# Delta attention on one core: rates, values and output projection issued in parts between runs of small products, and GpSimd's decays placed elsewhere

**Trace summary.** The page is one execution under the profiler, slowest core; times in us unless marked ns, Lnnn a source line. Parts: engine busy times, 40 slices in busy tenths (PEclk is TensorE's granted clock), DMA queues, the critical chain, the costliest instruction groups (busy, mean ns, idle before and its releaser), DMA issues. The chain is left out here.

```text
span 3719.0 us, 141826 instructions
## 1 busy us (share of the span) xinstructions
PE 3255.9 (88%) x62854; PEld 2466.6 (66%) x62854; DVE 2569.9 (69%) x5676; ACT 1383.9 (37%) x3203; POOL 951.1 (26%) x1051
## 2 busy tenths in 40 slices
PE   7775999997799999998999999989999999848888
PEld 4564999996566666766676676666666766535555
DVE  6873111111788788878887887778878888828887
ACT  2221222222345444444444444445444444421111
POOL 2343222221222322232222223222322232211110
PEclk9886999998899999999999999999999999979998
DMA  2116666673000000000000000000000000010000
GB/s 68 53 49 223 182 187 188 185 250 90 8 8 7 12 8 8 10 10 8 7 10 9 8 7 10 9 8 7 11 9 8 8 12 6 5 46 16 23 23 13
DMA packets 98174, 168.17 MB, mean 45 GB/s; under 512 B 15400, under 2 KB 71976, under 8 KB 97312
## 3 DMA queue, kind: packets, MB, share of 16 engines
q1 hardware_dynamic: 76976, 136.07, 11.0%
q0 software_dynamic: 19440, 21.97, 4.2%
q10 hardware_dynamic: 1152, 1.06, 0.1%
HBM read 118.86 MB, written 38.09 MB: 42 GB/s over the span
## 5 line engine op out<-in xcount | busy, mean ns | idle before, releaser
L1066 POOL TENSOR_TENSOR da_M<-da_M,da_decay 128x512 f32<-128x512 f32 x256 | 269.4, 1075 | 732.5 <-DVE da_prev_end L1178 408.6
L1373 ACT COPY da_Ub<-da_U 32x256 f32<-32x256 f32 x1024 | 412.1, 402 | 17.1
L1203 DVE TENSOR_TENSOR da_eGn<-da_eGn,da_z 128x30 f32<-128x30 f32 (+14 forms) x960 | 352.1, 367 | 32.9
L1202 DVE TENSOR_TENSOR da_z<-da_eGn 128x30 f32<-128x30 f32 (+14 forms) x960 | 344.2, 359 | 27.6
L1668 PE MATMUL da_C<-da_Ub,da_Km 128*64 128x256 f32 x2048 | 298.9, 411 | 3.8 <-issue 1.6
L840 PEld LDWEIGHTS le_ps_qkv<-le_scr,le_up 128*128 128x128 f32 x2272 | 265.9, 193 | 4.8 <-ACT le_scr L670 1.8
L840 PE MATMUL le_ps_qkv<-le_scr,le_up 128*128 128x128 f32 x2272 | 267.9, 277 | 1.2 <-ACT le_scr L670 1.2
L1499 PE MATMUL da_unit<-early_buffer,da_xnT 128*128 128x512 f32 x512 | 259.2, 630 | 5.5 <-ACT da_xnT L1319 2.3
L1506 PE MATMUL da_unit<-da_xnT,early_buffer 128*128 128x128 f32 x2048 | 247.1, 277 | 9.9 <-ACT da_eGn L1358 9.9
L1506 PEld LDWEIGHTS da_unit<-da_xnT,early_buffer 128*128 128x128 f32 x2048 | 238.2, 192 | 19.0 <-ACT da_eGn L1358 17.4
L1226 DVE TENSOR_TENSOR da_M<-da_C,da_M 128x512 f32<-128x512 f32 x256 | 176.2, 688 | 72.5 <-PE da_C L1668 68.6
(11 more groups left out here) (299 smaller groups left out, 7057.1 us busy)
## 6 DMA issues: line engine op xcount, KB each, us to landing
le_up<-in_upT SPq DMA_DIRECT2D x71, 1024.0 KB, 5.1
le_scr<-moe_slots SPq DMA_DIRECT2D x71, 129.0 KB, 4.3
le_down<-in_downT SPq DMA_DIRECT2D x8, 1024.0 KB, 12.1
early_buffer<-in_x SPq DMA_DIRECT2D x16, 256.0 KB, 4.0
moe_acc<-le_y SPq DMA_DIRECT2D x32, 128.0 KB, 2.3
da_x<-moe_acc SPq DMA_DIRECT2D x128, 32.0 KB, 1.8
stream<-da_xz SPq DMA_DIRECT2D x128, 32.0 KB, 1.6
stream<-da_y POOLq DMA_DIRECT2D x128, 32.0 KB, 3.0
```

What stands on the lines that cost most here:

```text
L1066: ins = nc.gpsimd.tensor_tensor(st_, st_, decay[:, par, rec, 2 * g:2 * g + 2].rearrange("p a b -> p (a b)").unsqueeze(2).to_broadcast([P, ...
L1202: c.link(tt(t, Xm[:, s + 1:C, s:s + 1].to_broadcast([P, below, s]), Xm[:, s:s + 1, 0:s].to_broadcast([P, below, s]), ALU.mult))
L1203: c.link(tt(Xm[:, s + 1:C, 0:s], Xm[:, s + 1:C, 0:s], t, ALU.add))
L1373: ins = nc.scalar.copy(Ub[rows_of(b), :, :, b, :], U[rows_of(b), rec])
```

**Timings so far.**

| | before |
|---|---|
| median of 3 runs | 3720.13 us (3717.05 to 3722.45) |
| profiled execution, its span | 3720.78 us, 3719.0 us |
| PE, PEld, DVE busy | 3255.9 (88%), 2466.6 (66%), 2569.9 us (69%) |
| ACT, POOL busy | 1383.9 (37%), 951.1 us (26%) |
| 2100 to 2300 us: PE, DVE, POOL busy | 184.72, 165.13, 55.89 us |
| the same stretch, granted clock | 0.97 |

**Task.**

```python
B, T, DM, H, DH = (4, 1024, 256, 16, 64)     # T as the inputs have it
q, k, v = xn @ Wq.T, xn @ Wk.T, xn @ Wv.T     # each 16 heads of 64
alpha = sigmoid(xn @ Wa.T + ba); aR = sigmoid(xn @ WaR.T + baR)
beta = sigmoid(xn @ Wb.T + bb);  gamma = sigmoid(xn @ Wg.T + bg)
def step(carry, inp):
    S, R = carry
    kn = k_t / maximum(norm(k_t), 1e-12)
    pred = einsum('bhji,bhj->bhi', S, kn)
    r = clip(v_t - pred, -1.0, 1.0)
    S = a_t[..., None] * S
    kp = einsum('bhd,bhde->bhe', kn, S)
    S = S + b_t[..., None, None] * kn[..., None] * (v_t - kp)[..., None, :]
    o = einsum('bhji,bhj->bhi', S, q_t)
    R = aR_t[..., None] * R
    kpR = einsum('bhd,bhde->bhe', kn, R)
    R = R + g_t[..., None, None] * kn[..., None] * (r - kpR)[..., None, :]
    o = o + einsum('bhji,bhj->bhi', R, q_t)
    return (S, R), o
out = os @ Wo.T + residual
```

**Change tried.** TensorE's order: the output projection of chunk i-1 goes from between the two halves of the queries to between the gram products and the third group's calls, in four parts of two products; each 512-column product of the rates and of the first half of the values is issued in two parts, with small products between them; the gates and the norms of the keys move up. The norms of the keys are computed by sequence, 32 products with 32-column weights in place of 8 with 128-column weights. The banks of `unit` are shared out anew: the last gram group no longer uses bank 0. VectorE issues its products, its gram outputs and the steps of its solve at other places in the same period. GpSimd's decays of groups 0 and 1 move ahead of the sending of the outputs and wait for VectorE's third set of products, the decay of group 2 waits for the end of the triangular solve. ScalarE's order follows. The diff is cut to its core; ScalarE's period, the turned keys and TensorE's waits that follow the new banks are left out.

```diff
-        RATE_BANK = (0, 2, 1, 2)
+        RATE_BANK = (0, 2, 0, 0)
         GROWN = ((0, 1, 2), (2, 1, 0))
-        OUT_BANK = (2, 0, 0, 0)
-        BANKS, GRAMS = ((1, 2), (0, 1), (1, 2), (0, 1)), (2, 3, 0, 1)
+        OUT_BANK = (2, 2, 2, 0)
+        KEY_BANK = (1, 0, 2, 0)
+        BANKS, GRAMS = ((1, 2), (0, 1), (1, 2), (1, 2)), (2, 3, 0, 1)
...
+                if prepare:
+                    need(pool, prod_ready, (i + 1) * 4 + 3)
+                    rescale(i + 1, 1 - par, 0)
+                    rescale(i + 1, 1 - par, 1)
                 if put:
                     put_out(i - 1)
                 if prepare:
-                    for g in range(3):
-                        rescale(i + 1, 1 - par, g)
                     scaled_values(i + 1, 1 - par, 0)
                     scaled_values(i + 1, 1 - par, 1)
+                    need(pool, tt_ready, i + 2)
+                    rescale(i + 1, 1 - par, 2)
...
+                if half == 0:
+                    need(dve, rows_read, n)
...
+                if prepare:
+                    norms_of_keys(n)
                 if state:
                     clipped(i, par, 0)
-                if prepare:
-                    norms_of_keys(n)
-                if state:
                     update(i, 0, 0)
                 if norm:
                     norm_last(i + 2)
                 if prepare:
                     gates(n)
+                    products(n, pn, 1, 1)
                 if state:
                     state_rows(i, 1)
                     update(i, 0, 1)
                 if prepare:
-                    products(n, pn, 1, 1)
+                    products(n, pn, 0, 0)
+                    gram_out(n, pn, 2)
+                if state:
+                    clipped(i, par, 1)
                 if norm:
                     add_bias(i + 2, 0)
                 if prepare:
-                    gram_out(n, pn, 2)
-                if state:
-                    clipped(i, par, 1)
+                    products(n, pn, 1, 0)
+                if state:
                     update(i, 1, 0)
-                if prepare:
-                    products(n, pn, 0, 0)
-                    products(n, pn, 1, 0)
-                if state:
-                    state_rows(i, 2)
...
                     state_rows(i, 3)
+                if prepare:
+                    substitute(7, 9)
+                if state:
                     update(i, 2, 1)
-                if norm:
-                    add_bias(i + 2, 2)
-                if prepare:
-                    substitute(6, 11)
+                if prepare:
+                    substitute(9, 12)
                 if state:
                     clipped(i, par, 3)
                 if norm:
                     add_bias(i + 2, 3)
-                if prepare:
-                    substitute(11, 14)
                 if state:
                     update(i, 3, 0)
                 if prepare:
-                    substitute(14, 20)
+                    substitute(12, C - 1)
+                    triangle_out(n)
                 if state:
                     update(i, 3, 1)
-                if prepare:
-                    substitute(20, C - 1)
-                    triangle_out(n)
...
+                if put:
+                    result(i - 1)
...
+            def rates(n, par, u, kk):
+                if kk == 0 and u == 0:
                     need(pe, xT_ready, n + 1)
                     need(pe, g_ready, (n - 1) * 6 + 6)
-                elif u == 1:
+                elif kk == 0 and u == 1:
                     need(pe, gram_done, once(n - 1, 0))
-                elif u == 2:
-                    need(pe, gram_done, once(n - 1, 3))
-                else:
-                    need(pe, a_ready, n * 4 + 2)
-                    need(pe, km_ready, once(n - 1, 0))
+                elif kk == 0:
+                    need(pe, a_ready, n * 4 + (1, 3)[u - 2])
+                    need(pe, gram_done, once(n - 1, 1))
+                    need(pe, out_ready, n - 2)
                 bank, cols = un[:, RATE_BANK[u]], slice((u % 2) * 512, (u % 2 + 1) * 512)
-                for kk in range(KD):
-                    ins = mm(bank, xnT[:, par, kk, :], wx[:, kk, u // 2, cols], start=(kk == 0), stop=(kk == KD - 1))
-                ins.then_inc(a_psum, 1)
+                ins = mm(bank, xnT[:, par, kk, :], wx[:, kk, u // 2, cols], start=(kk == 0), stop=(kk == KD - 1))
+                if kk == KD - 1:
+                    ins.then_inc(a_psum, 1)
...
-            def norms_of_keys(n):
-                need(pe, q_ready, n * 2 + 1)
-                need(pe, k_ready, n * 2 + 2)
-                for hp in range(NHP):
-                    ins = mm(un[:, 1, 2 * hp:2 * hp + 2], sq[:, hp, :], sel[:], start=True, stop=True)
-                ins.then_inc(n_psum, 1)
+            def norms_of_keys(n, half):
+                if half == 0:
+                    need(pe, q_ready, n * 2 + 1)
+                    need(pe, k_ready, n * 2 + 2)
+                for hp in range(half * HB, (half + 1) * HB):
+                    for b in range(B):
+                        ins = mm(un[rows_of(b), 1, 2 * hp:2 * hp + 2], sq[:, hp, rows_of(b)], sel[:], start=True, stop=True)
+                if half == 1:
+                    ins.then_inc(n_psum, 1)
...
+                    ins = mm(po[rw, q_, 1, j], FRof(par, hp)[f, 1, rw], M[f, 1, hp, b, :], start=False, stop=False, skip_group_check=True)
+                if g == 1:
+                    ins.then_inc(rows_read, 1)
 
             def solve(i, g, rec):
...
+            def result(i, part):
+                if part == 0:
+                    need(pe, oT_ready, (i + 1) * NG)
+                    if exists(i + 2):
+                        need(pe, gram_done, once(i + 2, 1))
+                    elif exists(i + 1):
+                        need(pe, km_ready, once(i + 1, 3))
+                for hp in (2 * part, 2 * part + 1):
                     ins = mm(un[:, 0, 0:D], oT[:, hp, :], wo[:, hp, :], start=(hp == 0), stop=(hp == NHP - 1))
-                ins.then_inc(out_psum, 1)
+                if part == 3:
+                    ins.then_inc(out_psum, 1)
 
             def period(i, par):
...
-                if put:
-                    result(i - 1)
-                if prepare:
                     queries(n, pn, 1)
                 if state:
                     solve(i, 0, 0)
+                if prepare:
+                    gates(n, pn)
+                    norms_of_keys(n, 0)
+                if state:
                     state_outputs(i, par, 0)
+                if prepare:
+                    norms_of_keys(n, 1)
+                if state:
                     inner_predicted(i, par, 0)
-                if prepare:
-                    norms_of_keys(n)
-                if state:
                     state_update(i, 0, 0)
                 if prepare:
-                    gates(n, pn)
...
-                if norm:
-                    turn_x(i + 2)
-                if state:
                     state_update(i, 0, 1)
                     state_predicted(i, par, 1)
+                    state_outputs(i, par, 1)
+                if norm:
+                    rates(i + 2, par, 0, 0)
+                if state:
                     solve(i, 1, 0)
-                    state_outputs(i, par, 1)
-                if norm:
-                    rates(i + 2, par, 0)
+                if norm:
+                    rates(i + 2, par, 0, 1)
                 if prepare:
                     gram(n, pn, 2)
                 if state:
                     inner_predicted(i, par, 1)
                     state_update(i, 1, 0)
                 if norm:
-                    rates(i + 2, par, 1)
+                    rates(i + 2, par, 1, 0)
                 if state:
                     solve(i, 1, 1)
                     inner_outputs(i, par, 1, 0)
+                if norm:
+                    rates(i + 2, par, 1, 1)
                 if prepare:
                     gram(n, pn, 3)
                 if state:
                     inner_outputs(i, par, 1, 1)
+                    state_update(i, 1, 1)
                     state_rows(i, par, 2)
-                    state_update(i, 1, 1)
+                if put:
+                    result(i - 1, 0)
+                if prepare:
+                    gram(n, pn, 0)
+                if put:
+                    result(i - 1, 1)
+                if state:
                     state_predicted(i, par, 2)
+                if prepare:
+                    gram(n, pn, 1)
+                if put:
+                    result(i - 1, 2)
+                if state:
                     solve(i, 2, 0)
                     state_outputs(i, par, 2)
-                if prepare:
-                    gram(n, pn, 0)
+                if put:
+                    result(i - 1, 3)
                 if state:
                     inner_predicted(i, par, 2)
-                if prepare:
-                    gram(n, pn, 1)
-                if state:
```

(171 more changed lines are left out.)

6 lines of the change are left out of this document (removed).

**Effect.** The kernel now needs 3.2% less time.

The changed kernel took 3597.74 us (median of 4 runs, 3594.37 to 3606.49), the kernel before beside it 3719.56 us: a ratio of 0.9676, 95% interval 0.9657 to 0.9695, so 122 us less. The profiled execution spans 3594.6 us.

What follows compares the result with a forecast made beforehand. TensorE was taken to bound the kernel, busy some nine tenths of the time in the delta attention. Pauses and norms less the first-solve loss gave about 2.2 us in each of 31 periods, 68 us: 3652 us, range 3596 to 3714.

Steps and rivals of the forecast that it cites:

- The pauses at issue, 1.5 to 2 us a period: TensorE's idle time at issue inside runs of small products; the moved projection and halved rates should recover 1.5 to 2 us a period.
- the two largest lines: TensorE lines with the most idle time at issue, 18.4 and 13.5 us, together 2.3 us a period.
- the halved rates: Rates' products issued in two parts; with the projection among the gram products, to take up most pauses, 1.5 to 2 us a period.
- The norms of the keys, 0.4 to 0.8 us less: TensorE's norms as 64 small instructions: about 1.1 us instead of 1.95, 0.8 us less, of which half may be lost.
- The half that more instructions were to take back: On TensorE, the norms' extra instructions may take back half of the 0.8 us gained.
- The loss at the first solve, 0.3 us a period: TensorE's next first solve comes up to 3.62 us earlier and waits for VectorE; VectorE's reordering should leave 0.3 us lost a period.
- The full 3.62 us: Strongest contrary case: TensorE waits it all at the first solve, costing 1.6 us a period, about 3770 us; slower had 0.14.
- GpSimd's decays, counted as nothing: GpSimd's decays at other moments may ease VectorE; counted as nothing in the sum.

**Why the prediction was right in direction and too small in size.**

The forecast was 3652 us, 68 us less, with 3596 to 3714 us as its range; measured were 3597.7 us, 122 us less. The sign held. That the time lies inside the range, by under 2 us, is luck: the kernel came out 0.28% apart, some 10 us, in two comparisons.

The main cause is the one that the forecast named: TensorE's order, with large work set inside runs of small products, so that its instructions come in time. TensorE's instructions come in blocks of 16,384 bytes, which hold some 127 products with their loads. In the kernel before, TensorE paused 93 times between 1400 and 2900 us without waiting for a semaphore, and every one of these pauses ended 1.2 to 1.6 us behind the landing of such a block. They came to 84.7 us, and to 26.8 us in the changed kernel. With the projection alone put back in one piece between the queries, all else as changed, they were 75.4 us again, and the kernel took 0.9791 of the time before, against 0.9676 and 0.9704 for the whole change. With the rates and values undivided as well it took 0.9861. So the order of the large work holds 1.6 to 1.9 of the 3.0 to 3.2%, about 60 to 70 us: the projection's place 0.9 to 1.2, the division of rates and values 0.7.

**The pauses at issue, 1.5 to 2 us a period, were sized too small.** From one projection to the next went 73.5 us before and 69.6 us after, as the mean of twenty periods, so the pauses went from 4.2 to 1.2 us a period, a gain of 2.9 us. The forecast started from the two largest lines, 2.3 us a period, and left out of the sum the smaller lines, 1.9 us. It also read the pauses as places; they are a spacing. In the kernel before, 127 products or a multiple lay between one pause and the next, so a projection spread over four places reaches more blocks than one moved whole. The forecast counted the halved rates among the causes here, and that is not shown: with the projection back, undividing the rates and values raised not the pauses (75.4 us divided, 66.9 us undivided) but TensorE's waits for other engines, from 46.5 to 78.5 us. The division with the projection spread was not tried by itself.

**The norms of the keys, 0.4 to 0.8 us less, held in size.** Their busy time went from 64.3 to 30.4 us, 1.06 us for each of 32 chunks. With the wide form put back, the kernel took 0.9743 of the time before, so the narrow form is worth 0.4 to 0.7%, at most 0.8 us a period. The half that more instructions were to take back did not show: the pauses were 26.9 us with the wide form and 26.8 us with the narrow one. Part of the gain is the clock (below), which the forecast did not have.

**The loss at the first solve, 0.3 us a period, was sized too small**, and the danger was rightly seen. The waits of TensorE for VectorE's first rows of the states rose from 5.9 to 22.5 us in the 1500 us, 0.3 to 1.0 us a period, and all waits for other engines from 31.7 to 51.6 us, about 0.8 us a period more. The full 3.62 us that the projection had taken just before the first solve did not come on top: VectorE's solve ended early enough to leave 1.09 us in the period around 2234 us.

**GpSimd's decays, counted as nothing, were the step that failed.** They are what makes the rest pay. With GpSimd's order of before under the new order of the others, the kernel took 3778.16 us, 1.0119 of the time before: the later projection held up the sending of the outputs, and the decays behind it fell on VectorE's solve, where one step of 30 columns took 3.99 us against 0.19 us, and TensorE waited 100.9 us for VectorE in the 1500 us, in place of 22.5 us. GpSimd's new order alone, in the kernel before, brought 0.4%. So the forecast's sum was not off by this term, but its mechanism was: the later projection had a price of some 160 us that the move of the decays took away. Of VectorE's 1920 operations of the solve, 66 ran beside a decay before, 153 with GpSimd's order of before in the changed kernel, and none after. In the changed kernel the decays run mostly while VectorE reads PSUM, and little lengthens. Timeline of GpSimd and then of VectorE there:

```profile
2233.49 2.04 POOL L1067 TENSOR_TENSOR da_M<-da_M,da_decay 128x512 f32<-128x512 f32 x2 [13.68 <-DVE da_TT L1215]
...
2259.61 4.09 POOL L1067 TENSOR_TENSOR da_M<-da_M,da_decay 128x512 f32<-128x512 f32 x4 [10.58 <-issue]
```

```profile
2233.27 0.66 DVE L1233 TENSOR_TENSOR da_M<-da_C,da_M 128x512 f32<-128x512 f32 x1
2233.85 0.40 DVE L1220 TENSOR_TENSOR da_W<-da_A,da_v 128x256 f32<-128x256 f32 x1
...
2234.95 1.13 DVE L1175 TENSOR_TENSOR da_FSh<-da_eG,da_KT 128x512 f32<-128x512 f32 x1
...
2260.49 0.43 DVE L1220 TENSOR_TENSOR da_W<-da_A,da_v 128x256 f32<-128x256 f32 x1 [1.01 <-PE da_A L1619]
2260.83 0.68 DVE L1233 TENSOR_TENSOR da_M<-da_C,da_M 128x512 f32<-128x512 f32 x1
2262.58 0.82 DVE L1194 TENSOR_TENSOR da_gm<-da_unit,da_mask 128x640 f32<-128x640 f32 x1 [1.07 <-PE da_unit L1587]
```

The operations that read PSUM (`da_A`, `da_C` or `da_unit`) keep 0.40 to 0.82 us. The one at 2234.95 us, with both inputs in SBUF, takes 1.13 us, and 0.69 us where it is at its shortest, and it ends only after the decay beside it. The Trainium skill, "SBUF — State Buffer", section "SBUF: two separate sides", says that VectorE operations with two SBUF inputs and GpSimd operations that read SBUF take the pair of ports that they share as an exclusive lock, for a whole instruction. The trace fits that: beside the four decays of 5.17 us, with GpSimd's order of before, only two operations of the solve got through, the first of them 3.99 us long, and the second ended 0.08 us behind the last decay. Whether the first stood still or ran slowly can't be read from its length.

**The granted clock was not in the sum.** It was 0.97 from 1400 to 2900 us before and 0.99 after: by the trace's clock records TensorE ran at half clock, the 1.2 GHz level, for 99 us of that stretch before and for 41 us after (55 us in a second profile of the changed kernel). Of the 21 half-clock stretches before, 11 stand behind pauses at issue. Below, in the kernel before, pauses of 1.21, 0.40 and 0.93 us come first, the last of which ended at 2196.88 us; eight instructions of the state update took 1.84 us behind them and 1.09 us at full clock. (Columns of the second view: stretch, length; busy time of PE, PEld, DVE, ACT, POOL; clock, DMA.)

```profile
2189.96 1.09 PE L1668 MATMUL da_C<-da_Ub,da_Km 128*64 128x256 f32 x8
...
2197.55 1.84 PE L1668 MATMUL da_C<-da_Ub,da_Km 128*64 128x256 f32 x8
```

```profile
2194.00:2196.00 2.00, 1.59 (x92) 1.08 (x75) 1.48 (x3) 1.93 (x6) 1.98 (x2) 1.00 0.05 12
2196.00:2198.00 2.00, 1.12 (x49) 0.91 (x51) 1.93 (x4) 0.09 (x1) 2.00 (x3) 0.94 0.03 8
2198.00:2200.00 2.00, 2.00 (x14) 0.74 (x14) 1.97 (x3) 0.00 (x0) 0.43 (x1) 0.50 0.00 0
```

The other 10 begin while the norms of the keys run or just behind them, and so do all seven after. With the norms put back in their wide form and nothing else, the pauses stayed as they were and half clock rose to 109 us, in 20 stretches that all begin there. So the clock does not hang on the pauses alone, and the narrow norms give some of it back.

The pauses, the norms' busy time and the waits for other engines come to a gain of some 3.1 us a period; a period became 4.0 us shorter. The 0.9 us left are open: the clock is in them, at half clock for 4.9 us a period before and 1.9 us after, and against it the price of dividing large products. What VectorE's new order is worth by itself was not tried: with the large work together again the kernel still gained 1.39%, of which GpSimd's order and the norms account for 0.8 to 1.1% if they add up.

**What to carry to other kernels.**

Where TensorE pauses without a semaphore, count the instructions between pauses and look for an instruction packet that lands just before each one ends: a constant count and such a packet mean a supply of instructions in blocks, and the cure is to spread large products so that no block holds small ones alone. Before a result is moved to a later place, follow what stands behind it in the order of every engine that waits for it; here GpSimd's decays did, and without their move the kernel would have been slower than before. Let GpSimd's work on SBUF run while VectorE reads PSUM, not beside a chain of short VectorE operations on SBUF.

**What the runs showed of the hardware that was not expected.**

TensorE's pauses recur at multiples of 127 products with their loads, 3.3 to 4.1 us apart where the supply is the limit, and each ends 1.2 to 1.6 us behind the landing of a 16,384-byte instruction packet. A VectorE operation of 0.19 us can take 3.99 us beside four GpSimd decays. In the changed kernel with the norms as 16 instructions of 128-column weights and two moving columns, half clock began with them or just behind them in 20 of some 21 periods; as 64 instructions of 32-column weights, in 7 and 9 of some 22 in two profiles. Dividing large products has a price of its own: the rates' products were busy for 284.9 us in place of 259.2 us, and the projection's for 144.0 us in place of 116.0 us, part of it overlapped with the small products beside them, and it paid all the same.
